# A graph kernel of 50,000 nodes: one fixed order for a dense tick and its edge tile, three banks in turn for the products, eight buffers for the loads of the combining passes

## The chip, the cores and the metric

The kernel runs on one core of a Trainium2 chip. The time is device microseconds of one execution, and the median of the runs counts. TensorE's granted clock is listed as a share of full speed, 2.4 GHz; its lower level is 1.2 GHz (0.50).

## The reference

x has 50,000 rows of 256, and there are 12,500 edges (src, dst), sorted by dst, each with attributes of 256 and of 128. All is float32.

```python
def gnn0(x):                      # L0
    m = x[src] @ W[:256] + edge_attr_256 @ W[256:]
    norm = where(deg > 0, rsqrt(max(deg, 1)), 0)     # deg: edges of each dst
    return segment_sum(m * norm[dst][:, None], dst, 50000) + h_bias
def conv(x, Wq, bq, Wk, bk, Wv, bv, We, be, Ws, bs):  # 4 heads of 64
    q, k, v, e = x @ Wq + bq, x @ Wk + bk, x @ Wv + bv, edge_attr_128 @ We + be
    alpha = sum(q[dst] * (k[src] + e), per head) / 8
    ex = exp(alpha - segment_max(alpha, dst)[dst])
    msg = (v[src] + e) * ex / (segment_sum(ex, dst)[dst] + 1e-16)
    return segment_sum(msg, dst, 50000) + x @ Ws + bs
x = layernorm(x + gnn0(x))
out = layernorm(x + conv2(relu(conv1(x))))
```

Most nodes are the dst of no edge. For these the result is a dense chain of matmuls and two layer norms; the rows of a dst are computed apart, edge tile by edge tile, and written over the dense ones at the end.

## The kernel before, in words

**Two streams of work.** The dense work takes the nodes in GROUPS = 98 groups of 512 rows (J = 4 rows in each of 128 partitions). For a group: load x, add the bias of the first layer (GpSimd, line 429), take mean and variance (VectorE, `moments`, lines 828 and 834), normalise (ScalarE, `normalise`, line 614), transpose (TensorE, line 1156) and split into a high and a low part (ScalarE 632, VectorE 855), h = x1 Ws1 + bs1 (`h_product`, lines 1166 and 1169), relu and its split (`h_high` line 623, `h_low` line 844), y = h Ws2 + bs2 (`y_product`, lines 1183 and 1187), add to x1 (`y_rows`, line 871), moments and normalise again, store. Each product is made of three passes (low by high, high by low, high by high). Matmuls of a split operand and of the bias row run in one accumulation.

The edges are cut into TILES = 100 tiles of 127 edges; slot 0 of a tile carries the sum of the tile before. They go through five stages: the first pass (messages of the first layer, summed by dst), a first convolution pass, a softmax over the runs of equal dst, a first combining pass; and convolution, softmax and combining again for the second convolution.

**The order is written out by hand**, in one block for each engine, with waits on semaphores. The dense work is cut into quarters: `dense(k, q)` is quarter q of tick k, and tick k works on several groups at once, in a pipeline: moments and factors for group k, the first normalise for k-1, transposes for k-2, h for k-3, y for k-4, the second normalise for k-5, the store for k-6. `quarters(start, count, i, parts)` gives the quarters that stand at place i of parts. From FIRST_QUARTER = -8 to LAST_QUARTER = 416 they are spread over the stages: 364 over the 107 steps of the first pass, 8 in the short stage behind it (IN_ROWS, which computes where the rows of a dst lie), 10 in each softmax, 32 in the first combining pass. In a step of the first pass each engine takes the whole of `first_pass(o)` first, and then the step's three or four quarters. On TensorE a tick is y half 0, h half 0, y half 1, h half 1 with the transposes.

**PSUM.** Of eight banks, 0 and 1 take transposes (T_BANK), 2 and 3 the halves of h (H_BANK), 4 both halves of y (Y_BANK), 5 to 7 the work of the edges. So h half m waits for `hT_lo` of the same half one tick earlier (line 1163), and a y half for `y_sum` of the half before it (line 1181).

**The edge tile of the first pass.** Step o: on TensorE `g_transposes(o + 1)` (line 1200), `messages(o)` (1210), `g_sums(o - 1)` (1220); on ScalarE `rhs(o - 1)` (lines 582 and 587: the copy of the messages and the carried row), `degree(o - 2)`, `g_high(o + 1)` (639); on VectorE `g_rows(o - 2)` (889 to 891), `g_low(o + 1)` (863), `equal(o + 2)` (874: which slots have the same dst). GpSimd issues two gathers and two steps of the node map; SyncE loads attributes and e_row, and stores.

**A combining pass.** For tile t, SyncE loads e_row (`load_row`, line 296) and c_in (`load_sv`, line 389), both into EB = 4 buffers, three tiles ahead; `load_sv` waits until `weighed` and `c_z` have freed the buffer. GpSimd's `weigh` (lines 541 and 542) multiplies by the exponentials, ScalarE's `carry` (line 736) writes the carried row from the sum before, TensorE sums (line 1355), VectorE's `out_rows` takes e_nrm (1095, 1103), the next `equal` (874) and e_z (1117), and in the second pass moments and factors (1100, 1107, 1124, 1127). ScalarE finishes e_o (760 or 762); in the first pass SyncE stores it in h_table, in the second GpSimd scatters it to the output.

e_sd, where the convolution passes gather their rows, is also the place where the softmax works (m_area).

## Time and profile before

| what | us |
|---|---|
| median of 3 runs | 2878.2 |
| lowest and highest | 2871.01, 2893.74 |
| the profiled execution | 2865.69 |
| its span | 2863.9 |

The profile is of one execution. Stretches are us from the span's start. Of each engine its busy time in a stretch is given, with the count of instructions; PE is TensorE's matmuls, PEld its weight loads, DVE VectorE, ACT ScalarE, POOL GpSimd, SPq the issues of SyncE. "[1.11 <-ACT e_rhs L582]" behind an instruction says that its engine sat idle 1.11 us before it, and what released it. PEclk is TensorE's granted clock.

### The profile page before, as it was taken

How to read it: one execution, taken by the hardware profiler on the slowest of the kernel's cores; microseconds unless marked ns; L12 is line 12 of the kernel's file. 1: busy time of each engine (PE TensorE's matmuls, PEld its weight loads, DVE VectorE, ACT ScalarE, POOL GpSimd, SP SyncE). 2: the span in 40 equal slices, each digit the busy share in tenths (PEclk: the TensorE clock that was granted, in tenths of full speed). 3: DMA queues.
4: the chain of work that ended last, by engine and by line, in shares of the span. 5: the costliest groups of instructions: out<-in, count | busy, mean ns of one | idle time of the engine just before them, and what ended most of it. 6: DMA issues, size and time to landing. Idle time of an engine off the chain costs nothing. (4 is left out here: it accounts for less than half of the span.)

```text
span 2863.9 us, 46372 instructions
## 1 busy us (share of the span) xinstructions
PE 2222.9 (78%) x12226; PEld 1767.6 (62%) x12226; DVE 1983.4 (69%) x6669; ACT 1399.0 (49%) x3397; POOL 1430.5 (50%) x1510
## 2 busy tenths in 40 slices
PE   4878878778888888779999997555579999974443
PEld 3766666667666666658888886334357777751111
DVE  7777777777777777767777777665556566567776
ACT  4655655555565555546665664433333333333333
POOL 7555555544555554256666662322244444415665
PEclk9999999999999999989999999776689999975555
DMA  6454444444444444245555553555555555535554
GB/s 187 146 144 139 139 133 136 135 128 142 146 139 152 140 137 140 80 125 170 176 170 168 172 176 120 159 158 163 165 163 166 166 168 164 168 116 153 155 159 123
DMA packets 303029, 428.59 MB, mean 150 GB/s; under 512 B 47428, under 2 KB 204240, under 8 KB 302768
## 3 DMA queue, kind: packets, MB, share of 16 engines
q1 hardware_dynamic: 262768, 335.62, 37.8%
q0 software_dynamic: 40000, 90.00, 11.0%
q8 instruction: 101, 1.65, 0.2%
q14 instruction: 160, 1.31, 0.2%
HBM read 244.82 MB, written 182.53 MB: 149 GB/s over the span
## 5 line engine op out<-in xcount | busy, mean ns | idle before, releaser
L614 ACT ACTIVATE d_x<-d_x,d_rs 128x256 f32<-128x256 f32 x784 | 405.9, 589 | 199.0 <-DVE d_rs L814 199.0
L429 POOL TENSOR_TENSOR d_x<-d_x,b_all 128x1024 f32<-128x1024 f32 x98 | 237.9, 2428 | 485.3 <-DMA d_x<-in_x 485.1
L1295 PE MATMUL bank<-w_qs,e_inT 128*128 128x512 f32 (+1 forms) x1800 | 435.4, 383 | 0.0
L1355 PE MATMUL bank<-e_rhs,e_eq 128*128 128x260 f32 x400 | 211.0, 626 | 288.6 <-ACT e_rhs L736 226.1
L1187 PE MATMUL bank<-w_qs,d_hT 128*128 128x256 f32 x2352 | 376.2, 308 | 0.0
L1169 PE MATMUL bank<-d_x1T,w_qs 128*128 128x512 f32 x1176 | 368.0, 451 | 0.0
L1295 PE MATMUL bank<-w_kv,e_inT 128*128 128x512 f32 x1200 | 347.2, 424 | 0.0
L1187 PEld LDWEIGHTS bank<-w_qs,d_hT 128*128 128x128 f32 x2352 | 330.3, 204 | 10.0 <-issue 3.9
L1355 PEld LDWEIGHTS bank<-e_rhs,e_eq 128*128 128x128 f32 x400 | 91.8, 283 | 394.4 <-issue 356.1
L1295 PEld LDWEIGHTS bank<-w_qs,e_inT 128*128 128x128 f32 x1800 | 308.5, 192 | 40.6
L1210 PE MATMUL bank<-w,e_inT 128*128 128x256 f32 x1200 | 183.0, 307 | 133.7 <-ACT e_rhs L582 133.7
L623 ACT ACTIVATE d_hT<-bank 128x512 fp32r<-128x512 f32 x196 | 116.1, 592 | 345.2 <-PE bank L1169 345.2
L974 DVE TENSOR_TENSOR e_inT<-bank,e_inT 128x512 fp32r<-128x512 f32 x200 | 137.6, 688 | 205.6 <-ACT e_inT L676 205.2
L828 DVE BATCH_NORM_STATS2 d_st<-d_x 128x6 f32<-128x256 f32 x784 | 274.8, 412 | 3.6 <-issue 0.3
L1169 PEld LDWEIGHTS bank<-d_x1T,w_qs 128*128 128x128 f32 x1176 | 240.7, 205 | 57.4 <-issue 6.5
L712 ACT ACTIVATE e_sv<-bank 128x256 f32<-128x256 f32 x200 | 77.0, 385 | 392.8 <-PE bank L1295 392.8
L844 DVE SCALAR_TENSOR_TENSOR d_hT<-bank,d_hT 128x512 fp32r<-128x512 f32 x196 | 133.2, 680 | 184.3 <-ACT d_hT L623 183.9
L1210 PEld LDWEIGHTS bank<-w,e_inT 128*128 128x128 f32 x1200 | 164.0, 208 | 154.2 <-issue 154.2
L1295 PEld LDWEIGHTS bank<-w_kv,e_inT 128*128 128x128 f32 x1200 | 226.2, 189 | 42.7
L736 ACT ACTIVATE e_rhs<-bank 1x260 f32<-1x260 f32 x198 | 74.4, 376 | 314.4 <-POOL e_rhs L542 293.1
L541 POOL COPY e_rhs<-ex 128x4 f32<-128x4 f32 x200 | 37.1, 185 | 370.9 <-DMA c_in<-self_val 275.6
L432 POOL DMA_INDIRECT e_sd<-h_table,src_at x100 | 99.9, 999 | 199.3 <-PE bank L1288 189.1
(171 smaller groups left out, 4966.6 us busy)
## 6 DMA issues: line engine op xcount, KB each, us to landing
self_val<-e_sv SPq DMA_DIRECT2D x200, 256.0 KB, 2.6
c_in<-self_val SPq DMA_DIRECT2D x200, 256.0 KB, 2.8
d_x<-in_x SPq DMA_DIRECT2D x98, 512.0 KB, 5.0
out<-d_x SPq DMA_DIRECT2D x97, 512.0 KB, 3.1
e_row<-in_dst_rows SPq DMA_DIRECT2D x300, 64.0 KB, 3.6
e_attr<-in_attr SPq DMA_DIRECT2D x100, 128.0 KB
z_table<-e_sd SPq DMA_DIRECT2D x100, 128.0 KB, 4.2
z_table<-e_z SPq DMA_DIRECT2D x100, 128.0 KB, 3.6
```

The source lines that it names most:

```text
L429: nc.gpsimd.tensor_tensor(v, v, b0_all[:, None, :].to_broadcast([P, J, D]), ALU.add).then_inc(x_biased, 1)
L432: nc.gpsimd.indirect_dma_start(out=dst, out_offset=None, in_=table, in_offset=bass.IndirectOffsetOnAxis(ap=index, axis=0), bounds_check=ro ...
L614: last = nc.scalar.activation(v, v, ACT.Identity, bias=d_rs[:, 1, which, j:j + 1], scale=d_rs[:, 0, which, j:j + 1])
L623: nc.scalar.activation(d_hT[:, g % 2, HI, m * GROUP:(m + 1) * GROUP], H_BANK[m][:, :], ACT.Relu).then_inc(hT_hi, 1)
L828: last = nc.vector.bn_stats(d_st[:, which, j, :], d_x[:, g % DB, j * D:(j + 1) * D])
L844: nc.vector.scalar_tensor_tensor(d_hT[:, g % 2, LO, c], H_BANK[m][:, :], 0.0, d_hT[:, g % 2, HI, c].bitcast(F32), ALU.max, ALU.subtract).t ...
L974: nc.vector.tensor_tensor(e_inT[:, t % 2, LO, :], IN_BANK[t % 2][:, :], e_inT[:, t % 2, HI, :].bitcast(F32), ALU.subtract)
L1169: last = nc.tensor.matmul(H_BANK[m][:, :], w_qs[0][:, w, kk, o:o + P], d_x1T[:, g % 2, d, kk * GROUP:(kk + 1) * GROUP], start=False, stop= ...
L1187: last = nc.tensor.matmul(dst, d_hT[:, g % 2, d, at:at + P], w_qs[1][:, w, kk, D:2 * D], start=False, stop=(d, w, kk) == (HI, HI, 1))
L1210: last = nc.tensor.matmul(GM_BANK[:, 0:D], cols(e_inT[:, t % 2, d, :], kk), w0[:, w, kk, :], start=(d, w, kk) == (LO, HI, 0), stop=(d, w, ...
L1295: last = nc.tensor.matmul(out_, cols(e_inT[:, t % 2, d, :], first + kk), w[:, p, kk, col:col + width], start=False, stop=(d, p, kk) == (HI ...
L1355: nc.tensor.matmul(TOT_BANK[t % TB][:, 0:CW], e_eq[:, t % EB, :], e_rhs[:, t % EB, :], start=True, stop=True).then_inc(c_tot, 1)
```

## The change

**A tick is one piece, with its tile inside.** In the first pass `ticks(i)` gives the whole ticks of step i, none or one: 94 ticks over 107 steps, from FIRST_TICK = -2 to FOR_EDGES = 92. What was quarter by quarter behind the tile is now one list for each engine. TensorE: h half 0, h half 1, transposes of x1, the tile's transposes, y half 0, y half 1, messages, sums. ScalarE: the tile's rhs and degree, deviations, h_high 0, normalise of two of the four x rows, h_high 1, x1_high, g_high, normalise of the other two, normalise of y. VectorE: moments, factors, h_low 0, the tile's g_rows and equal, h_low 1, x1_low, y_rows 0, g_low, y_rows 1, moments. Elsewhere `dense(k, q)` keeps its quarters, with the same new contents.

**Banks.** H_BANK and Y_BANK become W_BANK, banks 2 to 4, which the four products of a tick use in turn (`h_use`, `y_use`). The waits of `h_product` and `y_product` follow: each waits for the reader of the product three before it.

**Where dense work stands.** IN_SOFTMAX is 8 in the first softmax and 0 in the second; IN_ROWS and IN_COMBINE stay at 8 and 32.

**Eight buffers.** e_row and c_in get CB = 8 buffers, and their semaphores too. e_sd is now the upper half of c_in, so `load_sv` of tile 4 waits for `exp_done`. Rows are loaded seven tiles ahead, c_in six.

The diff, cut to its core; GpSimd and SyncE take `for k in ticks(i): dense(k, 0)` in the same way, and the readers of c_in and e_row use `t % CB` and `n % CB`.

```diff
 DB = 9
-
-
-FIRST_QUARTER, LAST_QUARTER = -8, 4 * (GROUPS + 6)
-IN_ROWS, IN_SOFTMAX = 8, 10
+CB = 8
+
+
+
+FIRST_TICK, LAST_TICK = -2, GROUPS + 6
+IN_ROWS = 8
+IN_SOFTMAX = (8, 0)
 IN_COMBINE = 32
-FOR_EDGES = LAST_QUARTER - 2 * IN_SOFTMAX - IN_COMBINE - IN_ROWS
+FOR_EDGES = LAST_TICK - (IN_ROWS + sum(IN_SOFTMAX) + IN_COMBINE) // 4
...
-        e_sd = sb("e_sd", [P, EB, 2, D])
+
+        c_in = sb("c_in", [P, CB, 2 * D])
+        e_sd = c_in[:, EB:CB, :].rearrange("p b (r d) -> p b r d", r=2)
...
-        T_BANK, H_BANK, Y_BANK = (bank[0], bank[1]), (bank[2], bank[3]), bank[4]
+        T_BANK, W_BANK = bank[0:2], bank[2:5]
...
+        def ticks(i):
+
+            n = FOR_EDGES - FIRST_TICK
+            return range(FIRST_TICK + n * i // EDGE_STEPS, FIRST_TICK + n * (i + 1) // EDGE_STEPS)
+
+
+        def h_use(g, m):
+            return W_BANK[(4 * (g + 3) + m) % 3][:, :]
+
+        def y_use(g, m):
+            return W_BANK[(4 * (g + 4) + 2 + m) % 3][:, :]
+
+        def row_landed(n):
+            return 16 * (n // CB + 1)
+
+        def c_landed(l, t):
+            return 16 * (l * len(range(t % CB, TILES, CB)) + t // CB + 1)
...
             for i in range(EDGE_STEPS):
                 first_pass(FIRST_STEP + i)
-                for k, q in quarters(FIRST_QUARTER, FOR_EDGES - FIRST_QUARTER, i, EDGE_STEPS):
-                    dense(k, q)
-            at = FOR_EDGES
+                for k in ticks(i):
+                    dense(k, 0)
+            at = 4 * FOR_EDGES
...
                     u = l * TILES + t
-                    reused(sp, weighed, u, EB)
-                    reused(sp, c_z, u, EB)
-                    sp.dma_start(c_in[:, t % EB, :], rows_of(self_val[l], t * P)).then_inc(c_loaded[t % EB], 16)
+                    if t == EB:
+                        sp.wait_ge(exp_done, l + 1)
+                    if t >= CB:
+                        sp.wait_ge(weighed, u - CB + 1)
+                        sp.wait_ge(c_z, u - CB + 1)
+                    sp.dma_start(c_in[:, t % CB, :], rows_of(self_val[l], t * P)).then_inc(c_loaded[t % CB], 16)
...
-                for t in range(-3, TILES + 4):
-                    if t + 3 < TILES:
-                        reused(sp, c_eq, l * TILES + t + 3, EB)
-                        load_row(t + 3)
-                    load_sv(t + 3)
+                for t in range(-7, TILES + 4):
+                    if t + 7 < TILES:
+                        reused(sp, c_eq, l * TILES + t + 7, CB)
+                        load_row((l + 1) * TILES + t + 7, t + 7)
+                    load_sv(t + 6)
                     if l == 0:
                         store_h(t - 3)
-                        for k, q in quarters(at, IN_COMBINE, t + 3, TILES + 7):
-                            dense(k, q)
+                        if t >= -3:
+                            for k, q in quarters(at, IN_COMBINE, t + 3, TILES + 7):
...
             def dense(k, q):
                 if q == 0:
                     deviations(k)
-                    normalise(0, k - 1, k)
+                    h_high(k - 3, 0)
+                    normalise(0, k - 1, k, range(2))
                 elif q == 1:
-                    h_high(k - 3, 0)
-                elif q == 2:
-                    normalise(1, k - 5, k)
-                else:
                     h_high(k - 3, 1)
                     x1_high(k - 2)
-
-            def first_pass(o):
+                elif q == 2:
+                    normalise(0, k - 1, k, range(2, J))
+                else:
+                    normalise(1, k - 5, k, range(J))
+
+            for i in range(EDGE_STEPS):
+                o = FIRST_STEP + i
                 rhs(o - 1)
                 degree(o - 2)
+                for k in ticks(i):
+                    dense(k, 0)
+                    dense(k, 1)
                 g_high(o + 1)
-
-            for i in range(EDGE_STEPS):
-                first_pass(FIRST_STEP + i)
-                for k, q in quarters(FIRST_QUARTER, FOR_EDGES - FIRST_QUARTER, i, EDGE_STEPS):
-                    dense(k, q)
-            at = FOR_EDGES
+                for k in ticks(i):
+                    dense(k, 2)
+                    dense(k, 3)
+            at = 4 * FOR_EDGES
...
             def dense(k, q):
                 if q == 0:
+                    moments(0, k, k)
                     factors(k)
-                    moments(0, k, k)
+                    h_low(k - 3, 0)
+                elif q == 1:
+                    h_low(k - 3, 1)
+                    x1_low(k - 2)
+                elif q == 2:
                     y_rows(k - 4, 0)
-                elif q == 1:
-                    h_low(k - 3, 0)
-                elif q == 2:
+                else:
                     y_rows(k - 4, 1)
                     moments(1, k - 4, k)
-                else:
-                    h_low(k - 3, 1)
-                    x1_low(k - 2)
-
-            def first_pass(o):
+
+            for i in range(EDGE_STEPS):
+                o = FIRST_STEP + i
+                for k in ticks(i):
+                    dense(k, 0)
                 g_rows(o - 2)
+                if 0 <= o + 2 < TILES:
+                    dve.wait_ge(row_in[(o + 2) % CB], row_landed(o + 2))
+                    reused(dve, g_tot, o + 2, EB)
+                    equal(o + 2, o + 2).then_inc(g_eq, 1)
+                for k in ticks(i):
+                    dense(k, 1)
+                    dense(k, 2)
                 g_low(o + 1)
-                if 0 <= o + 2 < TILES:
-                    dve.wait_ge(row_in[(o + 2) % EB], landed(o + 2))
-                    reused(dve, g_tot, o + 2, EB)
-                    equal(o + 2).then_inc(g_eq, 1)
-
-            for i in range(EDGE_STEPS):
-                first_pass(FIRST_STEP + i)
-                for k, q in quarters(FIRST_QUARTER, FOR_EDGES - FIRST_QUARTER, i, EDGE_STEPS):
-                    dense(k, q)
+                for k in ticks(i):
+                    dense(k, 3)
...
-                if g:
-                    pe.wait_ge(hT_lo, 2 * (g - 1) + m + 1)
+
+                if g >= 1 and m == 0:
+                    pe.wait_ge(hT_lo, 2 * g)
+                elif g >= 2:
+                    pe.wait_ge(y_sum, 2 * (g - 2) + 1)
...
-                if g or m:
-                    pe.wait_ge(y_sum, 2 * g + m)
+
+                if g >= 1 and m == 0:
+                    pe.wait_ge(y_sum, 2 * g)
+                elif m == 1 and g + 1 < GROUPS:
+                    pe.wait_ge(hT_lo, 2 * (g + 1) + 1)
...
             def dense(k, q):
                 if q == 0:
-                    y_product(k - 4, 0)
+                    h_product(k - 3, 0)
                 elif q == 1:
-                    h_product(k - 3, 0)
-                elif q == 2:
-                    y_product(k - 4, 1)
-                else:
                     h_product(k - 3, 1)
                     x1_transposes(k - 2)
+                else:
+                    y_product(k - 4, q - 2)
...
-            def first_pass(o):
+                pe.wait_ge(x1T_lo, 2 * min(k - 2 + (q >= 2), GROUPS))
+                pe.wait_ge(hT_lo, min(2 * (k - 3) + min(q, 2), 2 * GROUPS))
+                pe.wait_ge(y_sum, min(2 * (k - 4) + max(q - 2, 0), 2 * GROUPS))
+
+            for i in range(EDGE_STEPS):
+                o = FIRST_STEP + i
+                for k in ticks(i):
+                    dense(k, 0)
+                    dense(k, 1)
                 g_transposes(o + 1)
+                for k in ticks(i):
+                    dense(k, 2)
+                    dense(k, 3)
                 messages(o)
                 g_sums(o - 1)
-
-            for i in range(EDGE_STEPS):
-                first_pass(FIRST_STEP + i)
-                for k, q in quarters(FIRST_QUARTER, FOR_EDGES - FIRST_QUARTER, i, EDGE_STEPS):
-                    dense(k, q)
-            at = FOR_EDGES
+            at = 4 * FOR_EDGES
```

## Rows read from the trace of the kernel before

**Rows 1.** The chain that ended last, by line: share of the span
```profile
DMA e_row<-in_dst_rows 6%; PE bank L1295 5%; DMA c_in<-self_val 4%; DVE e_z L1117 2%; ACT e_inT L676 2%; DMA out<-e_o,last_idx 2%; PE bank L1283 2%; PE bank L1292 1%; PE bank L1312 1%; DVE e_atT L976 1%; POOL e_rhs L542 1%; PE bank L1355 1%; DVE e_inT L974 1%; DVE e_eq L874 0%; PE bank L1288 0%
```

**Rows 2.** Busy time by stage: first pass, first convolution, softmax, combining; second softmax, combining
```profile
core 0: us, PE busy (x) PEld busy (x) DVE busy (x) ACT busy (x) POOL busy (x), PEclk, DMA share, GB/s
...
27.00:1203.00 1176.00, 944.05 (x6076) 800.34 (x6076) 870.21 (x2587) 675.90 (x1524) 612.72 (x486) 0.97 0.45 138
...
1231.00:1750.00 519.00, 500.50 (x2900) 416.72 (x2900) 365.66 (x1200) 306.93 (x801) 333.20 (x301) 0.98 0.53 164
...
1750.00:1792.00 42.00, 24.78 (x132) 21.05 (x132) 33.17 (x92) 17.45 (x33) 5.05 (x4) 0.84 0.35 116
...
1792.00:2096.00 304.00, 177.71 (x585) 122.11 (x585) 183.91 (x851) 112.28 (x289) 82.40 (x202) 0.70 0.57 162
...
2547.00:2564.00 17.00, 5.11 (x25) 4.00 (x25) 13.49 (x43) 3.97 (x7) 0.00 (x0) 0.55 0.42 124
...
2564.00:2864.00 300.00, 120.61 (x200) 50.12 (x200) 211.13 (x1099) 109.18 (x302) 177.80 (x300) 0.50 0.48 145
```

**Rows 3.** Order of time in the first pass, TensorE: start us, us, what
```profile
500.14 0.39 PE L1166 MATMUL bank<-ones_bf,bias_mm 128*128 128x512 bf16 x1
...
500.18 1.76 PE L1169 MATMUL bank<-d_x1T,w_qs 128*128 128x512 f32 x6
...
501.78 1.03 PE L1156 MATMUL bank<-ident,d_x 128*128 128x128 f32 x8
...
502.65 0.38 PE L1200 MATMUL bank<-ident,e_sd 128*128 128x128 f32 x2
...
504.36 1.66 PE L1210 MATMUL bank<-w,e_inT 128*128 128x256 f32 x12 [1.11 <-ACT e_rhs L582]
...
505.86 0.59 PE L1220 MATMUL bank<-e_rhs,e_eq 128*128 128x257 f32 x2
...
506.29 0.27 PE L1183 MATMUL bank<-bias_mm,ones_bf 128*128 128x256 bf16 x1
...
507.95 0.39 PE L1166 MATMUL bank<-ones_bf,bias_mm 128*128 128x512 bf16 x1
```

**Rows 4.** Order of time around two biases; line 814's durations (ns); x's transfer
```profile
506.49 2.38 POOL L429 TENSOR_TENSOR d_x<-d_x,b_all 128x1024 f32<-128x1024 f32 x1 [5.70 <-DMA d_x<-in_x]
...
506.56 2.34 DVE L814 SCALAR_TENSOR_TENSOR d_rs<-d_mv,d_rs 128x8 f32<-128x8 f32 x1
...
518.52 2.36 POOL L429 TENSOR_TENSOR d_x<-d_x,b_all 128x1024 f32<-128x1024 f32 x1 [4.50 <-DMA d_x<-in_x]
...
519.75 0.69 DVE L844 SCALAR_TENSOR_TENSOR d_hT<-bank,d_hT 128x512 fp32r<-128x512 f32 x1 [2.44 <-ACT d_hT L623]
...
L814 DVE SCALAR_TENSOR_TENSOR d_rs<-d_mv,d_rs x102: 166/168/3071, 33.4 to 2555.0; 128x8 f32<-128x8 f32 x102
...
d_x<-in_x SPq DMA_DIRECT2D x98, 512.0 KB, 5.0
```

**Rows 5.** Waits from 1840 to 2090 us; then order of time, first combining pass
```profile
POOL e_rhs L541 <- DMA c_in<-self_val: 164.9, 72, 4.6
...
DVE e_eq L874 <- DMA e_row<-in_dst_rows: 83.7, 46, 3.4
...
1800.05 0.16 DVE L1095 TENSOR_SCALAR e_nrm<-bank 128x4 f32<-128x4 f32 x1
...
1801.52 0.16 DVE L1095 TENSOR_SCALAR e_nrm<-bank 128x4 f32<-128x4 f32 x1
...
1947.34 3.12 PE L1169 MATMUL bank<-d_x1T,w_qs 128*128 128x512 f32 x6
```

**Rows 6.** Order of time at the start of the second combining pass
```profile
2568.77 0.38 ACT L736 ACTIVATE e_rhs<-bank 1x260 f32<-1x260 f32 x1 [1.45 <-PE bank L1355]
...
2576.43 0.16 DVE L1095 TENSOR_SCALAR e_nrm<-bank 128x4 f32<-128x4 f32 x1
...
2578.54 0.16 DVE L1095 TENSOR_SCALAR e_nrm<-bank 128x4 f32<-128x4 f32 x1
```

More of the change, by code:

```diff
@@ L606, in deviations, with normalise @@
                 nc.scalar.activation(d_dev[:, :, :], d_mv[:, (k - 1) % 2, :, :, 1], ACT.Sqrt, bias=ln_eps[:, 0:1]).then_inc(d_dev_done, 1)
-            def normalise(which, g, k):
+            def normalise(which, g, k, rows):
                 if not 0 <= g < GROUPS:
@@ L611, in normalise @@
                 act.wait_ge(d_factor, k)
-                for j in range(J):
+                for j in rows:
                     v = d_x[:, g % DB, j * D:(j + 1) * D]
                     last = nc.scalar.activation(v, v, ACT.Identity, bias=d_rs[:, 1, which, j:j + 1], scale=d_rs[:, 0, which, j:j + 1])
-                last.then_inc((x1_done, y_done)[which], 1)
+                if J - 1 in rows:
+                    last.then_inc((x1_done, y_done)[which], 1)
             def h_high(g, m):
@@ L1116, in out_rows @@
                             c = slice(h * C, (h + 1) * C)
-                            last = nc.vector.scalar_tensor_tensor(e_z[:, b, c], tot[:, c], e_nrm[:, h:h + 1], c_in[:, b, c],
+                            last = nc.vector.scalar_tensor_tensor(e_z[:, b, c], tot[:, c], e_nrm[:, h:h + 1], c_in[:, t % CB, c],
                                                                   ALU.mult, ALU.add)
@@ L1330, in _ @@
                 last.then_inc(aT, 1)
-                for k, q in quarters(at, IN_SOFTMAX, 0, 3):
+                for k, q in quarters(at, IN_SOFTMAX[l], 0, 3):
                     dense(k, q)
```

79 lines of the change are left out of this document (38 added, 41 removed).

## The prediction

> **What bounds the kernel now.** I read four views: the chain that ended last, then busy time by stage, then the waits and the order of time inside the longest stage and inside both combining passes. The chain names only things late in the run [rows 1]: transfers of e_row and c_in lead it, with 6% and 4% of the span. That is 10% in all, and c_in is loaded in the combining passes alone, so it says little of the first 1200 us. The table by stage says more [rows 2]. The first pass takes 1176 us, with TensorE busy 944, VectorE 870, ScalarE 676 and GpSimd 613: no engine is full, although the granted clock is 0.97. The first convolution pass of the edges shows what full looks like: 500.5 of 519 us. So the first pass is bound by waits between engines, while both convolution passes are bound by TensorE's work and are not touched by the change.
>
> In the first pass TensorE waits for instance before the edge messages, 1.11 us for ScalarE's e_rhs [rows 3]: line 582's copy stands in ScalarE's queue behind dense work. The other stalls are those of line 1183, which waits for the single Y bank.
>
> **What a tick costs TensorE when nothing waits.** Differences of starts in a stretch of the first pass [rows 3] give:
> - an h product 501.78 - 500.14 = 1.64 us
> - the 8 transposes of x1, 502.65 - 501.78 = 0.87
> - a y product 507.95 - 506.29 = 1.66
> - the 12 matmuls of messages 505.86 - 504.36 = 1.50
> - the sums 506.29 - 505.86 = 0.43
> - the 4 transposes of an edge tile, half of 0.87, 0.44
>
> A tick is 2 x 1.64 + 0.87 + 2 x 1.66 = 7.47, an edge tile 0.44 + 1.50 + 0.43 = 2.37. A tick with its tile is 9.84 us.
>
> **The new order.** FIRST_TICK -2 to FOR_EDGES 92 makes 94 ticks in 107 steps, where 364 quarters (91 ticks) stood before. Tick k issues h for group k-3, transposes for k-2 and y for k-4. So the pass has about 89 pairs of h products, 90 sets of transposes, 88 pairs of y products and 100 tiles: 89 x 3.28 + 90 x 0.87 + 88 x 3.32 + 100 x 2.37 = 292 + 78 + 292 + 237 = 899 us. The same numbers for 91 ticks give about 876 against the 944 that the row shows, because a busy group's latency is counted too when a wait follows it; the true packed figure may lie 3% higher.
>
> Is anything late in the new order? I lay one tick out, with TensorE at 0. The h products end at 1.6 and 3.3, the transposes at 4.2, those of the tile at 4.6, y at 6.3 and 7.9, messages at 9.4, sums at 9.8. VectorE starts its tick at about 0.8: it follows the last y product by one y_rows (0.7) and one set of moments (1.7). Each wait of TensorE then looks like this:
> - y(k-4, 1) wants the bank of h(k-3, 0), that is h_low, which ends near 3.5. TensorE asks at 6.3.
> - h of the next tick wants x1_low, which ends near 6.4. It is asked at 9.8.
> - y(k-4, 0) wants y_rows of the tick before, done before 0.
> - messages want the low half and e_rhs of the step before; line 582's copy now stands first in ScalarE's step, right behind the previous messages.
>
> The circle from h_low through y (1.7), y_rows (0.7), two sets of moments (3.5), factors (0.3) and back to h_low (0.6) is about 7 us and shorter than 9.84. ScalarE has 676 us of work, VectorE 870 for 91 ticks. Neither fills the new pass of some 950 us. I find no wait that ends last but TensorE itself.
>
> To 899 I add the 27 us before the pass [rows 2], about 20 while the pipeline fills (in the first steps a tile's latency counts, not TensorE's work), 5 for VectorE's last y_rows and moments, and 3% (27) for what I see of busy groups. The pass then ends at 978 instead of 1203: **-225 us**. Bounds: -250 if all packs as above, -120 if each tick keeps 1.1 us of waits.
>
> **GpSimd's lock on VectorE.** The bias of line 429 takes 2.36 us, and VectorE's line 814, normally 0.17, took 2.34 when it began just behind it; line 844, which reads PSUM, took its usual 0.69 inside such a bias [rows 4]. In the new order the instructions that can be hit are factors (near 1.8 us after VectorE's start of a tick) and equal (near 3.5). The bias starts when x lands: y_done near 8.4, issue 0.5 later, 5.0 us of transfer, so near 4.1 of the following tick. It falls between equal and the next factors, but by 0.5 us only. I take nothing for it, since TensorE has 3 us of cover; a hit in every tick is the first rival below.
> The Trainium skill ("SBUF — State Buffer", section on SBUF's two separate sides) says that the shared port pair is an exclusive lock held for the whole instruction, taken also by VectorE operations with two SBUF inputs. The trace agrees: 2.34 for 0.17 us. By that rule the same conflict decides the first rival.
>
> **Combining passes.** SyncE issues in order, and with four buffers the load for tile t+3 waits for c_z of tile t-1; VectorE's equal and GpSimd's weigh then wait for the landing (83.7 and 164.9 us in 250) [rows 5]. With eight buffers a load is issued six or seven tiles ahead, and a landing of 3 us is covered. What is next? In the second combining pass, the early tiles, whose loads had already landed, show VectorE at its own pace: 2578.54 - 2576.43 = 2.11 us a tile. The loop of ScalarE's carry and TensorE's sum takes 0.38 + 1.45 = 1.83 at the lower clock [rows 6]. GpSimd has 177.8 us of work for 100 tiles, 1.8 each [rows 2]. Now the pass takes 300 us, of which some 20 are its start and its last scatters, so 2.8 a tile. At 2.15, 100 tiles save **-64 us** (bounds -40 and -70).
>
> In the first combining pass VectorE alone needs 1801.52 - 1800.05 = 1.47 us a tile [rows 5], and 1.83 is the carry loop at the lower clock; at a granted 0.70 I take 1.6, so 160. Dense work in it shrinks: quarters 384 to 415 are ticks 96 to 103, of which only 5 have h, 4 transposes, 6 y products, some 40 us of TensorE at the full clock and some 34 of VectorE; half of both at either clock, less what hides behind the carry, I put at 55. With 10 for start and end the pass takes 225 instead of 304: **-79 us**. Bounds: -45 if the clock stays at the lower level and every product delays a carry, -110 if VectorE alone decides. DMA's share of 0.57 rises to 0.77, still under full. A store of h_table now waits on SyncE behind a load that waits for c_z two tiles ahead rather than one; e_o has four buffers, some 6 us, which covers it.
>
> The change adds one wait: SyncE holds the fifth c_in load until exp_done, since the upper four buffers of c_in now lie in e_sd, where the softmax works. Behind it stand the later loads of rows and c_in. Four c_in tiles and five rows are in by then, 6 us of work for VectorE, and the load needs 0.4 + 3 us: hidden; uncovered it would cost 3 us, once in a pass.
>
> **Softmax stages.** The first has 8 quarters instead of 10, the second none instead of 10. The second took 17 us, of which dense work on VectorE is some 3 [rows 2]. The first took 42, so about 28 for 2.5 ticks; two ticks are 22. **-6 and -3.** Bounds 0 and -15 together. IN_ROWS keeps its 8 quarters: 0. The h_low, normalise and moments that change places are the same instructions, no more and no fewer.
>
> **The sum.** -225 - 64 - 79 - 9 = -377. The profiled execution took 2865.7 us for a span of 2863.9, so 2489. It stands 12.5 below the median of 2878.2, 0.4%, which is the scatter of the runs. I forecast **2490 us**, a ratio of 0.865 to the median.
>
> **Rivals.**
> - The lock. If the bias meets equal or factors in each tick, VectorE's tick, about 9.2 (870 us over 91 ticks with their tiles, less overlap), becomes 9.2 + 2.2 = 11.4 and passes TensorE's 9.84. The pass is then 94 x 11.4 + 13 x 1.6 + 27 + 20 = 1140, 160 later than forecast: 2650. For it: a margin of only 0.5 us. Against: a stall moves VectorE and ScalarE, and so the next load, away from the meeting.
> - The combining passes keep another wait (the store of h_table behind e_o's four buffers, GpSimd behind scatters, a slower DMA at a share of 0.77) and save 40 together, not 143: 2595. For it: DMA is the fullest there of all stages. Against: the first tiles after each softmax, already loaded, run at 1.5 and 2.1 us.
> - The three banks in turn only change what TensorE waits for. If a tick with its tile still takes 12.5 us, the pass is 94 x 12.5 + 13 x 2.4 + 47 = 1253, 50 us more than now; with the rest unchanged, 2765. Against: the layout by hand leaves 2.8 us of slack at the tightest bank.
> - Slower than before. The granted clock of TensorE falls to its lower level (1.2 GHz) in the first pass, because each product now waits briefly for its bank. At the lower level the six products of line 1169 take 3.12 us [rows 5] against 1.76 for the same at 2.4 GHz [rows 3], 1.8 times. 899 us at that price is 700 more. The 377 saved are gone when more than half of the pass runs so; with all of it, 3190. Against: the clock is 0.97 with today's gaps, 0.98 in a convolution pass with TensorE full [rows 2]. It is 0.50 only in the last combining pass, where TensorE does little.
> The Trainium skill ("TensorE: Matmul & The Clock Gate", section on psum-queue depth-cycling) tells of a kernel that cycled through banks in each iteration, idled briefly between groups and lost clock again and again. That rule would make it 3190; the trace of before, with shorter and rarer gaps to come, does not bear it out.
>
> **How the numbers follow.** Forecast 0.63, with a range of its own of 2445 to 2545. The lock 0.13, the combining passes 0.13, banks 0.08, clock 0.03. For 8 in 10 the range has to hold the forecast's case, the combining passes and the lock partly at work: 2435 to 2640. A measurement tells about 1% here. All cases but the last are faster by more than that: faster 0.96, within 1% 0.01, slower 0.03.
>
> **What would show it.** In the profile after: TensorE busy over 93% in the first pass, which ends near 980; "ACT d_hT from PE" and the wait of line 1210 for e_rhs nearly gone; the lines of factors and equal at 0.2 and 0.3 us on the mean. In the combining passes no wait of weigh and equal for DMA, e_nrm every 2.15 us in the second, and a pass of 225 in the first. It is wrong if the first pass ends after 1080, if TensorE's main releaser there is VectorE, if weigh still waits for c_in, or if the clock in the first pass is below 0.9.

## The result, and the profile after

The changed kernel takes 2423.16 us (median of 4 runs, 2420.74 to 2429.16), against 2883.03 for the kernel before on the same chip: ratio 0.8409, 95% interval 0.837 to 0.8448. Its profiled execution took 2420.74 us for a span of 2418.9. It came out 67 us below the forecast of 2490, and 12 us below the low end of the range.

Where the time went, from the starts of four instructions in each profile (the copy to m_end behind the first pass, the memset of alpha behind each convolution, the exponential behind each softmax; us):

| stage | before | after | saved | forecast |
|---|---|---|---|---|
| first pass, to m_end | 1208.0 | 940.8 | 267 | 225 |
| IN_ROWS and convolution 1 | 542.1 | 538.6 | 4 | 0 |
| softmax 1 | 40.9 | 30.3 | 11 | 6 |
| combining 1 and convolution 2 | 755.8 | 656.2 | 100 | 79 |
| softmax 2 | 16.9 | 14.2 | 3 | 3 |
| combining 2, to the end | 300.2 | 238.8 | 61 | 64 |

Busy time by stage after (first pass, convolution 1, combining 1, combining 2), the view of [rows 2]:

```profile
core 0: us, PE busy (x) PEld busy (x) DVE busy (x) ACT busy (x) POOL busy (x), PEclk, DMA share, GB/s
27.00:934.40 907.40, 894.96 (x6139) 790.36 (x6226) 839.58 (x2656) 698.67 (x1562) 618.38 (x486) 1.00 0.59 181
962.00:1479.00 517.00, 498.78 (x2850) 415.26 (x2900) 363.70 (x1204) 305.19 (x801) 333.29 (x301) 0.98 0.53 165
1510.00:1715.00 205.00, 132.75 (x465) 81.75 (x470) 171.48 (x807) 99.78 (x266) 78.15 (x201) 0.76 0.77 236
2180.00:2419.00 239.00, 120.51 (x200) 50.01 (x200) 207.92 (x1101) 108.24 (x302) 178.31 (x300) 0.50 0.62 180
```

The first pass is now TensorE's own work: 895 of 907 us busy, at a granted clock of 1.00. Before it was 944 of 1176 at 0.97 [rows 2]. Combining 2 is VectorE's: 208 of 239 us, and in its middle 47.4 of 50.

TensorE in one tick of the first pass, from h to h (the counterpart of [rows 3]), and the only wait of TensorE from 100 to 900 us in the view of waits:

```profile
505.37 1.76 PE L1205 MATMUL bank<-d_x1T,w_qs 128*128 128x512 f32 x6
...
508.61 1.03 PE L1189 MATMUL bank<-ident,d_x 128*128 128x128 f32 x8
509.48 0.38 PE L1239 MATMUL bank<-ident,c_in 128*128 128x128 f32 x2
...
509.94 0.95 PE L1226 MATMUL bank<-w_qs,d_hT 128*128 128x256 f32 x6
...
513.23 1.60 PE L1249 MATMUL bank<-w,e_inT 128*128 128x256 f32 x12
514.67 0.59 PE L1259 MATMUL bank<-e_rhs,e_eq 128*128 128x257 f32 x2
515.13 1.76 PE L1205 MATMUL bank<-d_x1T,w_qs 128*128 128x512 f32 x6
```
```profile
PE bank L1249 <- ACT e_rhs L608: 0.8, 1, 0.8
```

No bracket with an idle time stands in the tick, which takes 515.13 - 505.37 = 9.76 us with its tile. The e_rhs that held TensorE 1.11 us in [rows 3] holds it once in these 800 us.

VectorE and GpSimd around one bias (the counterpart of [rows 4]):

```profile
506.14 1.37 DVE L858 BATCH_NORM_STATS2 d_st<-d_x 128x6 f32<-128x256 f32 x4
...
508.05 0.17 DVE L844 SCALAR_TENSOR_TENSOR d_rs<-d_mv,d_rs 128x8 f32<-128x8 f32 x1
...
509.51 0.28 DVE L904 TENSOR_SCALAR e_eq<-e_row,dst_f 128x128 f32<-128x128 int32 x1
```
```profile
510.19 2.40 POOL L455 TENSOR_TENSOR d_x<-d_x,b_all 128x1024 f32<-128x1024 f32 x1 [1.61 <-DMA d_x<-in_x]
```

VectorE's tick starts 0.77 after TensorE's, factors comes 1.9 into it, equal 3.4, and the bias 4.05, which is 0.4 us behind the end of equal: in this tick it is the layout by hand. It does not hold in every tick. From 60 to 900 us equal takes 0.40 us on the mean for a median of 0.28, since eight of 93 took 0.6 to 2.67 us beside a bias; of factors one did, with 2.29.

Combining 2 after, start of e_nrm in two successive tiles (counterpart of [rows 6]):

```profile
2300.53 0.16 DVE L1128 TENSOR_SCALAR e_nrm<-bank 128x4 f32<-128x4 f32 x1
...
2300.91 0.28 DVE L904 TENSOR_SCALAR e_eq<-e_row,dst_f 128x128 f32<-128x128 int32 x1
...
2302.67 0.16 DVE L1128 TENSOR_SCALAR e_nrm<-bank 128x4 f32<-128x4 f32 x1
```

It is 2.14 us here. Over the hundred tiles of the pass the median is 2.16 us and the mean 2.21.

### The profile page after: what moved, and what is told of

It reads as the page before. It is cut to its first block and busy times, and to the rows that moved or that the text cites. A ratio compares the mean times of both kernels' runs of the same rounds, so it can differ in the third digit from the quotient of the medians.

```text
span 2418.9 us, 46170 instructions
## 1 busy us (share of the span) xinstructions
PE 2116.3 (87%) x12039; PEld 1706.7 (71%) x12226; DVE 1925.3 (80%) x6669; ACT 1398.2 (58%) x3397; POOL 1430.6 (59%) x1510
## 5 line engine op out<-in xcount | busy, mean ns | idle before, releaser
L1205 PE MATMUL bank<-d_x1T,w_qs 128*128 128x512 f32 x1176 | 342.6, 437 | 14.4 <-DVE m_end L974 10.9
L1226 PE MATMUL bank<-w_qs,d_hT 128*128 128x256 f32 x2352 | 343.6, 296 | 0.0
L1226 PEld LDWEIGHTS bank<-w_qs,d_hT 128*128 128x128 f32 x2352 | 309.1, 192 | 2.7 <-issue 0.4
L1205 PEld LDWEIGHTS bank<-d_x1T,w_qs 128*128 128x128 f32 x1176 | 228.9, 195 | 55.5 <-issue 1.4
L458 POOL DMA_INDIRECT c_in<-h_table,src_at x100 | 99.8, 998 | 203.1 <-PE bank L1327 190.1
L458 POOL DMA_INDIRECT c_in<-z_table,src_at x100 | 101.2, 1012 | 150.0 <-PE bank L1327 96.2
L1150 DVE SCALAR_TENSOR_TENSOR e_z<-bank,e_nrm,c_in 128x64 f32<-128x64 f32 x800 | 170.1, 273 | 0.3
L1021 DVE BATCH_NORM_STATS2 e_st<-c_in 128x6 f32<-128x256 f32 x200 | 75.3, 418 | 115.2 <-POOL c_in L546 115.2
L1249 PE MATMUL bank<-w,e_inT 128*128 128x256 f32 x1200 | 162.6, 285 | 0.8 <-ACT e_rhs L608 0.8
```

Of the source, the lines that this page charges most:

```text
L458: nc.gpsimd.indirect_dma_start(out=dst, out_offset=None, in_=table, in_offset=bass.IndirectOffsetOnAxis(ap=index, axis=0), bounds_check=ro ...
L1150: last = nc.vector.scalar_tensor_tensor(e_z[:, b, c], tot[:, c], e_nrm[:, h:h + 1], c_in[:, t % CB, c], ALU.mult, ALU.add)
L1205: last = nc.tensor.matmul(h_use(g, m), w_qs[0][:, w, kk, o:o + P], d_x1T[:, g % 2, d, kk * GROUP:(kk + 1) * GROUP], start=False, stop=(d, ...
L1226: last = nc.tensor.matmul(dst, d_hT[:, g % 2, d, at:at + P], w_qs[1][:, w, kk, D:2 * D], start=False, stop=(d, w, kk) == (HI, HI, 1))
L1249: last = nc.tensor.matmul(GM_BANK[:, 0:D], cols(e_inT[:, t % 2, d, :], kk), w0[:, w, kk, :], start=(d, w, kk) == (LO, HI, 0), stop=(d, w, ...
```

## The experiments

The stages of each run's profile, cut as in the first table (us):

| kernel | first pass | rows, conv. 1 | softmax 1 | comb. 1, conv. 2 | softmax 2 | comb. 2 |
|---|---|---|---|---|---|---|
| buffers only | 1219.0 | 540.1 | 35.6 | 674.5 | 16.9 | 239.2 |
| order only | 939.7 | 538.9 | 30.3 | 750.2 | 14.2 | 303.1 |
| old banks | 1123.1 | 543.9 | 37.1 | 656.4 | 14.6 | 239.4 |
| tile apart | 1126.8 | 541.4 | 30.3 | 654.8 | 14.1 | 239.0 |
| equal later | 981.6 | 540.7 | 30.3 | 658.2 | 14.2 | 239.3 |
| c_in four deep | 945.6 | 541.5 | 30.3 | 699.0 | 14.6 | 300.2 |
| e_row late | 939.5 | 539.4 | 30.4 | 721.3 | 14.1 | 262.6 |
| IN_COMBINE 64 | 884.1 | 539.4 | 28.4 | 727.8 | 14.1 | 239.0 |
| IN_COMBINE 0 | 1000.5 | 534.2 | 14.1 | 631.7 | 14.2 | 238.9 |
| all ticks first | 1006.6 | 522.3 | 14.2 | 629.9 | 14.2 | 238.9 |
| equal on ScalarE, pass 2 | 940.3 | 539.1 | 31.3 | 653.0 | 15.5 | 222.9 |
| the same in both | 941.9 | 538.1 | 31.4 | 649.1 | 15.9 | 222.2 |

**Buffers only** (the kernel before with the buffer part of the change).

```diff
+CB = 8
-        c_in = sb("c_in", [P, EB, 2 * D])
+        c_in = sb("c_in", [P, CB, 2 * D])
-                    load_sv(t + 3)
+                    load_sv(t + 6)
```

> The kernel before with the eight buffers of c_in and e_row and SP's longer lookahead alone; order of the ticks, banks and IN_SOFTMAX as before. Theory (buffers and order are two separate gains): the first pass stays at 1203 us; combining pass 2, which has no ticks in it, takes all of its gain from the buffers, 300 to 239 us (-61); combining pass 1 gains part, since its ticks keep the old bank: 304 to 240-265. Sum 2883 - 61 - 50 = about 2770 us, ratio 0.96. Rival (TensorE or GpSimd bounds a combining tile and the order freed them): pass 2 stays at 290 to 300 and the sum is 2850 to 2883.

Measured 2730.18 us, ratio 0.9497 (0.9475 to 0.9519), 40 below the expected 2770. Combining 2 is as expected, and the first pass is 11 us longer than before instead of the same. Combining 1 gained 81 us, where 39 to 64 were expected. Its ticks with the old bank take little back.

**Order only** (the changed kernel with four buffers, e_sd apart again, and the old lookahead of three tiles for both loads; the core is shown).

```diff
-CB = 8
-                    load_sv(t + 6)
+                    load_sv(t + 3)
```

> The changed kernel with four buffers again for c_in and e_row and SP's lookahead of three tiles; fixed order and three banks in turn kept. Theory: the first pass ends at 934 us as in the changed kernel, softmax 1 at 30 us, combining pass 2 back at 300 us, combining pass 1 between 225 and 265. Sum 2423 + 61 + 20 to 60 = 2505 to 2545 us, ratio to before 0.87 to 0.885. Rival (the early rows in flight had a part in the first pass too): the first pass is 30 us or more longer than 934.

Measured 2581.57 us, ratio 0.8981 (0.8956 to 0.9007). The first pass is as in the changed kernel. Combining 1 with convolution 2 stays at 750, only 6 below before, so the expected 2505 to 2545 was too low by that stage: with late loads the new order gains almost nothing there. The buffers give 81 of its 100 us alone, the order 6 alone, and together 100.

**Old banks** (new order; h in banks 2 and 3, both halves of y in bank 4).

```diff
-            return W_BANK[(4 * (g + 3) + m) % 3][:, :]
+            return W_BANK[m][:, :]
-            return W_BANK[(4 * (g + 4) + 2 + m) % 3][:, :]
+            return W_BANK[2][:, :]
-                if g >= 1 and m == 0:
-                    pe.wait_ge(y_sum, 2 * g)
+                if g or m:
+                    pe.wait_ge(y_sum, 2 * g + m)
```

> The changed kernel with h in banks 2 and 3 and both halves of y in bank 4, waits as before; fixed order kept. Theory (the three banks are needed): the second half of y waits for VectorE's sum of the first, which stands behind h_low, x1_low on VectorE: 1.0 to 1.5 us more a tick of 91, first pass 934 + 90 to 140, in all 2530 to 2570 us, and TensorE waits for d_x or bank sums by VectorE some 100 us between 60 and 900 us. Rival (the order alone does it): first pass within 10 us of 934, in all 2420 to 2440 us.

Measured 2631.01 us, ratio 0.9156 (0.9132 to 0.918), above the expected 2530 to 2570: the first pass is 182 us longer, more than the 90 to 140 expected. TensorE's waits from 100 to 900 us, and its busy time in the whole pass:

```profile
PE bank L1218 <- DVE d_x L901: 103.1, 66, 2.9
```
```profile
27.00:1118.00 1091.00, 940.42 (x6138) 823.36 (x6226) 899.36 (x2657) 700.97 (x1563) 619.36 (x487) 0.96 0.50 151
```

There is one wait and it is the expected one, a second half of y waiting for the sum of the first. TensorE is idle 138 us longer over the pass. The rest of the 182 is its busy time, 45 us more for the same matmuls, at a granted clock of 0.96 for 1.00.

**Tile apart** (three banks; the tile's work whole ahead of the tick on TensorE, VectorE and ScalarE; TensorE's part shown).

```diff
-                    dense(k, 0)
-                    dense(k, 1)
                 g_transposes(o + 1)
-                for k in ticks(i):
-                    dense(k, 2)
-                    dense(k, 3)
                 messages(o)
                 g_sums(o - 1)
+                for k in ticks(i):
+                    for q in range(4):
+                        dense(k, q)
```

> The changed kernel with three banks in turn, but the tile's work whole ahead of the tick on TensorE, ScalarE and VectorE (g_transposes, messages, g_sums, then four quarters). Theory (the weave is needed): between a tile's transposes and its messages nothing lies on TensorE, and it waits for g_high and g_low, 1.5 to 2.5 us in each of 100 steps: first pass 934 + 150 to 250, in all 2570 to 2670 us. Rival (the banks do it, since a quarter more or less of lead is enough): first pass within 30 us of 934, in all under 2455 us.

Measured 2606.65 us, ratio 0.9054 (0.9031 to 0.9078): the first pass is 186 us longer. In order of time around a tile, TensorE:

```profile
508.58 0.38 PE L1232 MATMUL bank<-ident,e_attr 128*128 128x128 f32 x2
509.67 1.66 PE L1242 MATMUL bank<-w,e_inT 128*128 128x256 f32 x12 [0.70 <-ACT e_rhs L608]
512.02 0.67 PE L1252 MATMUL bank<-e_rhs,e_eq 128*128 128x257 f32 x2 [0.69 <-DVE e_z L918]
```

Messages and sums each wait 0.7 us. In the whole pass TensorE is busy 950 of 1095 us:

```profile
27.00:1122.00 1095.00, 949.88 (x6138) 810.39 (x6226) 860.85 (x2652) 698.63 (x1562) 617.40 (x486) 0.98 0.50 150
```

So the kernel with one of the two parts is 81 to 85 us shorter in the first pass than the kernel before, and the one with both 267. These are not the effects of banks and weave alone: both kernels also have whole ticks, the new order inside a tick, and three ticks more in the pass, and no run has these without either part. TensorE's idle time goes from 232 to 145 (banks), to 151 (order), to 12 (both); its busy time from 944 stays at 940 to 950 with either part, and falls to 895 only with both.

**Equal later** (on VectorE, from behind factors and h_low 0 to behind x1_low, into the time of the bias).

```diff
+                for k in ticks(i):
+                    dense(k, 1)
                 if 0 <= o + 2 < TILES:
                     dve.wait_ge(row_in[(o + 2) % CB], row_landed(o + 2))
                     reused(dve, g_tot, o + 2, EB)
                     equal(o + 2, o + 2).then_inc(g_eq, 1)
                 for k in ticks(i):
-                    dense(k, 1)
                     dense(k, 2)
```

> The changed kernel with VectorE's equal (and its wait for the row) moved behind h_low(., 1) and x1_low of the tick, where GpSimd's bias is at work (bias 510.19 to 512.59, equal would begin near 511.3). Nothing is left out. Theory (the pair of SBUF ports is held by one of the two): the mean of equal in the first pass rises from 0.3 to 1 us or more, VectorE, busy 46 of 50 us, has no room for it, and the first pass is 40 to 100 us longer than 934: 2460 to 2525 us. Rival (the stall moves VectorE and the next load away from the meeting, or no lock at all for this instruction): within 8 us of 2423.

Measured 2453.57 us, ratio 0.8525 (0.85 to 0.8551): 30 us above the changed kernel and below the expected 2460 to 2525. The profile is of the longest of the five runs, 2466.14 us, and in it the first pass is 41 us longer. VectorE's groups of equal from 60 to 900 us, first the changed kernel, then this one (busy us, mean ns), and one meeting in this one:

```profile
L904 DVE TENSOR_SCALAR e_eq<-e_row,dst_f 128x128 f32<-128x128 int32 x93 | 37.3, 401 | 0.0
```
```profile
L904 DVE TENSOR_SCALAR e_eq<-e_row,dst_f 128x128 f32<-128x128 int32 x91 | 85.8, 942 | 0.0
```
```profile
531.54 2.40 POOL L455 TENSOR_TENSOR d_x<-d_x,b_all 128x1024 f32<-128x1024 f32 x1 [1.60 <-DMA d_x<-in_x]
```
```profile
531.73 2.29 DVE L904 TENSOR_SCALAR e_eq<-e_row,dst_f 128x128 f32<-128x128 int32 x1
```

The mean rises by 0.54 us, 49 in 91 tiles, and 30 (by the medians) to 41 us (by this profile) of it are paid. The lock is real and the margin counts. But it is not met in every tick: 53 of these 91 took more than 0.4 us, and equal at 520.16 and 524.77 takes 0.28. The price is 30 to 41 us, not the 160 of the first rival. That the stall itself moves the engines apart is my reading; no run isolates it.

**c_in four deep** and **e_row late** (the changed kernel; one of the two loads late again in the combining passes).

```diff
-                    load_sv(t + 6)
+                    load_sv(t + 3)
-                    if t >= CB:
-                        sp.wait_ge(weighed, u - CB + 1)
-                        sp.wait_ge(c_z, u - CB + 1)
+                    if t >= EB:
+                        sp.wait_ge(weighed, u - EB + 1)
+                        sp.wait_ge(c_z, u - EB + 1)
```
```diff
-                    if t + 7 < TILES:
-                        reused(sp, c_eq, l * TILES + t + 7, CB)
-                        load_row((l + 1) * TILES + t + 7, t + 7)
                     load_sv(t + 6)
+                    if 0 <= t + 3 < TILES:
+                        reused(sp, c_eq, l * TILES + t + 3, EB)
+                        load_row((l + 1) * TILES + t + 3, t + 3)
```

> The changed kernel with the load of c_in four deep again (tile t+3 loaded after c_z of tile t-1), e_row still seven tiles ahead. Theory (two circles, each enough alone): c_z, issue 0.1, landing 2.8, weigh 0.8, ScalarE's carry 0.4 and e_dev 0.3, 1.3 on VectorE to the c_z two tiles on is 5.7 us for two tiles, 2.85 a tile: combining pass 2 takes 295 to 302 us (239 in the changed kernel), the whole 2423 + 58 + 30 to 50 = 2510 to 2530. Rival (e_row was the late one): pass 2 stays at 239 to 245, the whole under 2440.

> The changed kernel with e_row loaded for tile t+3 behind the load of c_in that waits for c_z of tile t-2, as late as before; c_in still six to seven tiles ahead. Theory (two circles): c_z, issue of c_in 0.4, issue and landing of the row 4.0, then equal and e_z 1.1 is 5.4 us for two tiles, 2.7 a tile: combining pass 2 takes 275 to 290 us, the whole 2423 + 35 to 50 + 20 to 40 = 2480 to 2515. Rival (c_in alone was the late one): pass 2 stays at 239 to 245, the whole under 2440.

Measured 2532.22 us (ratio 0.8786, 0.876 to 0.8813) and 2508.38 us (ratio 0.8713, 0.8686 to 0.874). The first is 2 us above its expected range, and puts combining 2 back at the 300 us of before. In its order of time the circle is to be read:

```profile
2381.90 0.33 SPq L414 DMA_DIRECT2D c_in<-self_val  x1
...
2382.28 0.18 POOL L567 COPY e_rhs<-ex 128x4 f32<-128x4 f32 x1 [1.22 <-DMA c_in<-self_val]
...
2383.07 0.38 ACT L766 ACTIVATE e_rhs<-bank 1x260 f32<-1x260 f32 x1 [2.11 <-POOL e_rhs L568]
...
2383.35 0.28 ACT L774 ACTIVATE e_dev<-e_mv,ln_eps 128x1 f32<-128x1 f32 x1
...
2383.66 0.16 DVE L1133 RECIPROCAL e_rs<-e_dev 128x1 f32<-128x1 f32 x1 [0.96 <-ACT e_dev L774]
...
2384.66 0.18 POOL L567 COPY e_rhs<-ex 128x4 f32<-128x4 f32 x1 [0.45 <-DMA c_in<-self_val]
```

A load goes out at 2381.90, right behind c_z, and weigh starts on it at 2384.66. The rows between show the same for the load before it: the landing releases weigh, weigh releases carry, e_dev stands behind carry on ScalarE, and VectorE sat idle 0.96 us for e_dev. So a tile still to come holds the present one. The second gave 263 us in combining 2, not 275 to 290, at a median of 2.32 us a tile:

```profile
2379.60 0.45 SPq L318 DMA_DIRECT2D e_row<-in_dst_rows  x1
...
2382.74 0.29 DVE L904 TENSOR_SCALAR e_eq<-e_row,dst_f 128x128 f32<-128x128 int32 x1
```

The row takes 3.1 us from issue to use here; I had put 4.0, the median of the whole run. Its sum came into the expected range only because combining 1 lost 65 us, twice what I gave it. So both loads had to be early. In combining 2 the late c_in costs 61 us and the late row 24; in combining 1 it is the other way round, 43 for c_in and 65 for the row.

**Where the ticks lie** (IN_COMBINE 64, IN_COMBINE 0, and 0 with IN_SOFTMAX (0, 0)).

```diff
-IN_SOFTMAX = (8, 0)
-IN_COMBINE = 32
+IN_SOFTMAX = (0, 0)
+IN_COMBINE = 0
```

> The changed kernel with IN_COMBINE 64 for 32: eight ticks move from the first pass into combining pass 1. Nothing is left out. Theory (TensorE full in the first pass at 7.4 us a tick, VectorE at 7.4 us a tick the fullest in combining pass 1 with some 24 us idle): first pass 934 - 59, combining pass 1 205 + 40 to 75: 2405 to 2440 us. Rival (the clock at 1.2 GHz in combining pass 1 prices a tick at 13 us of TensorE): 2450 to 2475.

> The changed kernel with IN_COMBINE 0 for 32: the eight ticks of combining pass 1 move ahead, so that the first pass has 102 ticks. Nothing is left out. The run with IN_COMBINE 64 gave 7.1 us a tick in the first pass and 8.9 in combining pass 1. Theory (the same prices hold for the last eight, which have only 40 us of TensorE's work): combining pass 1 205 - 40 to 50, first pass 934 + 40 to 50: 2413 to 2428 us, with the granted clock of combining pass 1 lower than 0.76. Rival (the carry circle at 1.2 GHz bounds combining pass 1 without any tick, 1.83 us a tile): pass 1 stays near 190 and the whole is 2440 to 2455.

> As the run with IN_COMBINE 0, and IN_SOFTMAX (0, 0) for (8, 0) too: only IN_ROWS keeps two ticks, the first pass has 104. Nothing is left out. Theory (a tick in softmax 1 costs what the second softmax without any shows, 30.3 - 14.2 = 16 us for two; in the first pass at most 7.4): softmax 1 14 to 17 us, the whole 5 to 12 us below that run. Rival (the clock falls in softmax 1 and the start of combining pass 1 without TensorE's ticks, and gives it back): within 3 us of that run.

Measured 2438.57 (ratio 0.8467, 0.8444 to 0.849), 2435.18 (0.8459, 0.8424 to 0.8493) and 2427.87 us (0.8438, 0.8404 to 0.8471): none beats the changed kernel. Eight ticks more in combining 1 cost 72 us there, 8.9 each, and save 57, 7.1 each. None at all costs the first pass 60 and saves 25 in combining 1, 16 in softmax 1 and 4 in the rows, whose ticks are now the last ones and have less in them; at 2435 it came out between the theory (2413 to 2428) and the rival (2440 to 2455). Combining 1 without ticks:

```profile
1550.00:1730.00 180.00, 120.58 (x200) 50.24 (x200) 136.70 (x697) 68.73 (x200) 75.17 (x199) 0.50 0.82 247
```

It goes at 1.78 us a tile with VectorE at 137 of 180 and the clock at 0.50, the lower level, close to the 1.83 of the carry circle of [rows 6]; from 1560 to 1720 us ScalarE's carry waits for TensorE's sum in 86 of its 90 tiles. With 32 quarters the clock is 0.76 and the pass takes 205. That the third kernel is 7 us below the second (2424 to 2430 us against 2429 to 2438) fits its number, but not my reason for it: softmax 1 already had no work left in its ticks (14.1), and the 12 us came out of IN_ROWS.

**Equal on ScalarE.** What bounds combining 2 now is VectorE at 2.14 us a tile, and ScalarE has half of its time free.

```diff
-                    if t + 3 < TILES:
+                    if l == 0 and t + 3 < TILES:
                         dve.wait_ge(row_in[(TILES + u + 3) % CB], row_landed(TILES + u + 3))
...
                     finish(t - 3 - l)
+                    if l and t + 3 < TILES:
...
+                        nc.scalar.activation(e_sq[:, :], e_row[:, n % CB, :], ACT.Square, bias=dst_neg[:, t + 3:t + 4]).then_inc(prep_done, 1)
+                        act.wait_ge(prep_done, 6 + u - TILES + 1)
+                        nc.scalar.activation(e_eq[:, b, :], e_sq[:, :], ACT.Relu, scale=-1.0, bias=one_col[:, 0:1]).then_inc(c_eq, 1)
```

> The changed kernel with combining pass 2's equal taken from VectorE and made on ScalarE by two instructions (the square of row minus dst, then Relu of 1 minus it). Nothing is left out. Theory (VectorE's own 2.14 us a tile bounds combining pass 2, and equal is 0.20 of it; ScalarE has 24 of 50 us to spare): 1.94 us a tile, the pass 219 us for 239, the whole about 2403. Rival (GpSimd at 1.8 us a tile, DMA, or ScalarE's carry now behind two more instructions is next at once): the pass stays at 235 or grows, 2420 to 2450.

> As the run with equal on ScalarE in combining pass 2, and in combining pass 1 as well. Theory (VectorE bounds pass 1 too, 171 of 205 us busy): pass 1 another 5 to 15 us shorter, the whole 2390 to 2400. Rival (carry stands behind dense work on ScalarE already, and DMA's share is 0.77 there): pass 1 the same or up to 20 us longer, 2403 to 2423.

Measured 2403.26 us (ratio 0.8344, 0.832 to 0.8367) and 2399.64 us (0.8343, 0.8317 to 0.8369). The first beats both kernels, as its theory had it. The second is not told apart from it: in combining 1 VectorE's busy time fell from 171 to 154 us and the pass from 205 to 202, where 5 to 15 were expected. So VectorE's own work is not what bounds that pass; ScalarE's busy time rose from 100 to 166 us by the same move, and whether that took a gain back no run shows. VectorE and ScalarE in the first:

```profile
2280.70 0.16 DVE L1146 TENSOR_SCALAR e_nrm<-bank 128x4 f32<-128x4 f32 x1
...
2282.68 0.16 DVE L1146 TENSOR_SCALAR e_nrm<-bank 128x4 f32<-128x4 f32 x1
```
```profile
2280.43 0.39 ACT L811 ACTIVATE e_sq<-e_row,dst_neg 128x128 f32<-128x128 int32 x1
2280.85 0.40 ACT L813 ACTIVATE e_eq<-e_sq,one_col 128x128 f32<-128x128 f32 x1
```

It is 1.98 us a tile here, where 1.94 was expected; the pass is 16 us shorter by the table.

## Why the prediction was wrong in its number

The direction held, and four of the six terms were within 5 us. The sum was short by 67 us, and the two large misses are both in terms that I had padded.

- **First pass, -225 forecast, -267 measured.** The packed work, 899 us, was right: TensorE is busy 895, and a tick with its tile takes 9.76 us for the 9.84 counted. What failed is the step "To 899 I add ... about 20 while the pipeline fills ... 5 ... and 3% (27)". Of these 52 us the profile shows 19: TensorE is idle 8.5 us from 27 us to its last matmul, and 10.3 from there to the copy; the 27 are not there at all. With the 4 us of packed work that makes 37 of the 42. The other 5 lie in the start of the count: the 225 are taken from 1203, and the copy to m_end starts at 1208.0. The 3% came from the kernel before, busy 944 against 876 counted. The prediction itself gave the reason, that a group's latency is counted when a wait follows it, and then added the 3% to a pass in which it found no wait. The experiments show the surplus as a property of the waits: it stays with either part alone (940 and 950) and is gone when both are in.
- **What TensorE waited for before.** The prediction names e_rhs and, for the other stalls, the single Y bank. TensorE's waits from 100 to 900 us in the kernel before:

```profile
PE bank L1210 <- ACT e_rhs L582: 93.0, 68, 4.0
PE bank L1183 <- DVE d_hT L844: 28.0, 40, 1.0
PE bank L1183 <- DVE d_x L871: 17.7, 15, 1.7
PE bank L1220 <- DVE e_z L891: 14.8, 17, 1.1
```

  At line 1183 it waited longer for h_low than for the bank. The bank comes to 18 us here and to 103 with the old banks in the new order: a view of waits names what came last, not what would come last once that is gone.
- **Combining 1, -79 forecast, -100 measured** with convolution 2. The pass took 205 and not 225. The terms were 160 for tiles, 10 for start and end and 55 for dense work. Without ticks it takes about 180, at 1.78 us a tile and not 1.6, so 160 was too low, and the ticks add 25 and not 55. The granted clock is 0.50 in the pass without them and 0.76 with them; that they give back a part of what they cost in this way is my reading, and no run isolates it. One sign of being wrong did appear: weigh still waits for c_in. From 1515 to 1700 us:

```profile
POOL e_rhs L567 <- DMA c_in<-self_val: 70.9, 62, 3.6
ACT e_rhs L766 <- POOL e_rhs L568: 1.7, 2, 1.1
```

  But ScalarE's carry, which comes behind weigh, waited for it 1.7 us here, and 114.7 us from 1840 to 2090 us in the kernel before; so this wait is hardly passed on.
- **Combining 2, -64 forecast, -61 measured.** 2.15 us a tile forecast, 2.16 measured as the median. The circle was told loosely, though. The text let equal and weigh wait for landings, side by side; it is ScalarE's order, carry before e_dev, that passes c_in's lateness on to VectorE, and e_row alone was worth 24 us.
- **Softmax, -6 and -3 forecast, -11 and -3 measured.** I had priced the two quarters alone. The stage takes 40.9 before, 35.6 with the early loads and the old order, 37.1 with the same 8 quarters and the old banks, and 30.3 with order and banks new, late loads or not. So banks or order have a part in it; how much is theirs is not shown.
- **IN_ROWS and convolution, 0 forecast, 4 measured**, within the 538.1 to 543.9 that the runs read which leave these quarters alone.
- **The rivals.** The lock is there (0.28 us becomes 2.29), and the hand layout kept clear of it in all but a few ticks; I forecast a mean of 0.3 us for equal, and it is 0.40. Provoked, it cost 30 to 41 us where 160 stood. "TensorE has 3 us of cover" was no ground: VectorE is busy 743 of 800 us, and a mean stall of half a microsecond came through. The Trainium skill ("SBUF — State Buffer", section on SBUF's two separate sides) says that the loser of the port pair is blocked for the whole instruction; by that rule an equal that starts at 531.73, behind a bias that ends at 533.94, ends with it, and its end at 534.02 agrees. The clock did not fall in the changed kernel: it is 1.00 in the first pass. The Trainium skill ("TensorE: Matmul & The Clock Gate", section on psum-queue depth-cycling) tells of brief idles between groups of matmuls under which the clock swings between its two levels. The changed kernel has no such idles from 100 to 900 us, so it is no test of that rule; the kernel with the old banks has one in most ticks, and its clock over the pass was 0.96, far from the lower level throughout that the 3190 us stood for. That the banks only change what is waited for fell too, though the kernel with the tile apart shows how near it was: it is 81 us shorter of 267.
- **The range.** Its low end allowed for 55 us less. The paddings in the likeliest case, 33 us too many in the first pass and 20 in combining 1, pointed the same way, and no case stood on the other side. The sum also starts from the profiled execution, 2865.7; taken from the median of 2878.2 the same 377 give 2501, so the miss of the mechanism is larger than the 67 us by these 11.

What stays open is why the two parts together give more than the sum of what each shows alone; the idle and busy times show that they do, not which of several short waits replaces which, nor what the steps that both kernels share are worth.

## What to carry to other kernels

When the packed work of the engine that will bound a stage is counted from differences of starts, add to it only what the profile shows at the place itself: a surplus of busy time seen in a stage full of waits goes with the waits. Test each part alone before crediting it, since here the kernels with one part gained 81 and 85 us and the one with both 267. A load that is late for one engine can hold another through the order of a third engine's queue; follow the circle to the instruction that stands behind the late one.

## What was not expected of the hardware

Short waits show twice in TensorE's rows, as idle time and as longer busy time. With old banks or the tile apart it waits about once a tick or more often, its granted clock over the pass is 0.96 and 0.98, and its matmuls are busy 940 and 950 us; without the waits it is 1.00, and the same matmuls are busy 895.

With the old banks the clock falls for short stretches: it is 0.57 from 200 to 204 us and 1.00 in the 4 us before. With the tile apart it is 1.00 all through from 100 to 150 us, and TensorE is idle there 6.7 us of the 50. Estimated from the mean clock, 895 / 0.96 = 932 and 895 / 0.98 = 913, the clock makes 37 of the 45 us with the old banks, and only 18 of the 55 with the tile apart. The rest fits the way in which busy time is counted: messages with a wait behind them are busy 1.66 us, and in the changed kernel the next instruction starts 514.67 - 513.23 = 1.44 us after theirs. No run separates the two.

In combining 1 the clock is 0.76 with the ticks of 32 quarters, and 0.50 without. In the same pass DMA was busy up to 0.87, at up to 270 GB/s, and from 1515 to 1700 us the load of c_in took a median of 4.1 us from issue to landing, for 3.1 in that pass before.
